# A plain first step in the second half of a key/value projection, latents' norm at other products, loads on another queue, half heads in the last attention units

## The edit

Step 15, the first of the second half, becomes a plain step of eight products as step 0 is, so the projection has 212 products in place of 211. GpSimd makes the second half's sums of weights during that step, each after the split of the plain weights; the fourth sum is made into another block. The copies of a plain step's results move from VectorE to ScalarE. The latents' loads begin at step 1, and the norm and transposes of one batch are spread over four steps. The loads of the latents for the queries (`load_xT`) are issued by ScalarE's queue. In the last units the output projection advances by seven half heads per slot in place of a list of 3 or 4 heads, SyncE issues the chunk loads ahead of the store of the attention, and the split of the next unit's queries stands earlier.

```diff
-PLAIN = 8
-SEQ = [(0, None)] * PLAIN
+PLAIN = (0, NT)
+Q = range(10, 18)
+SEQ = []
+for _k in range(STEPS):
+    if _k in PLAIN:
+        SEQ += [(_k, o) for o in Q]
+    else:
+        if _k - 1 in PLAIN:
+            SEQ.append((_k, P1))
+        SEQ += [(_k, P2), (_k, P6), (_k, P5), (_k, P7)]
+        if _k + 1 < STEPS and _k + 1 not in PLAIN:
+            SEQ.append((_k + 1, P1))
+        SEQ += [(_k, P4), (_k, P3)]
...
-W_AT = {_p + d: n for n, d in enumerate((1, 4, 6, 7, 9, 10, 12))}
-SUM_AT = {_p - 12: 0, _p + 2: 1, _p + 5: 2, _p + 7: 3}
-X0 = 2
+W_SUMS = (P6, P5, P7, P4)
+_q, _p = POS[NT, Q[0]], POS[NT - 1, P1]
+PLAIN_AT = {0: (0, 2), 1: (0, 3), _p + 2: (1, 0), _p + 5: (1, 1), _q: (1, 2), _q + 2: (1, 3)}
+SPLIT_AT = {6: (0, 0), 8: (0, 1), 9: (0, 2), 10: (0, 3), _q + 6: (1, 0), _q + 8: (1, 1), _q + 9: (1, 2), _q + 10: (1, 3)}
+POOL_SUM_AT = {5: (0, T4), _q + 1: (1, T3), _q + 3: (1, T2), _q + 5: (1, T1), _q + 7: (1, T4)}
+X0 = 1
...
-HEADS_AT = {OUT0 + 1 + n: c for n, c in enumerate((3, 3, 4, 3, 4, 3, 4, 4))}
+PARTS = 7
...
 # GpSimd
-                if o == P6 and 0 <= k - X0 < B:
-                    latent_rstd(k - X0)
+                if o == P2 and 0 <= k - 1 - X0 < B:
+                    latent_rstd(k - 1 - X0)
...
 # TensorE
-                if o == P4 and 0 <= k - X0 < B:
-                    turn_latents(k - X0)
+                if o == P4 and 0 <= k - 1 - X0 < B:
+                    turn_latents(k - 1 - X0)
...
 # VectorE
-                if o == P2 and 0 <= k - X0 - 1 < B:
-                    latents_lo(k - X0 - 1)
-                if o == P2 and 0 <= k - X0 < B:
+                if o == P1 and 0 <= k - 3 - X0 < B:
+                    latents_lo(k - 3 - X0)
+                if o == P3 and 0 <= k - X0 < B:
                     stats(k - X0)
-                if o == P5 and 0 <= k - X0 < B:
-                    normalise_latents(k - X0)
+                if o == P7 and 0 <= k - 1 - X0 < B:
+                    normalise_latents(k - 1 - X0)
...
 # ScalarE
+                if (k, o) == (STEPS - 1, P5):
+                    act.wait_ge(prod_done, POS[STEPS - 1, P2] + 1)
+                    for i in range(2):
+                        act.wait_ge(x_stored[i], 48 * B // 2)
+                    load_xT(0)
+                if j == PRODUCTS - 1:
+                    act.wait_ge(prod_done, POS[STEPS - 1, P5] + 1)
+                    load_xT(1)
...
 # SyncE, attention units
                 load_heads(u + AHEAD)
+                if u == OUT0 - 2:
+                    load_chunk(0)
+                    load_chunk(1)
+                if OUT0 + 1 <= u:
+                    load_chunk(u - OUT0 + 1)
                 if u >= 1:
                     if u + 1 < UNITS:
                         load_kT(u + 1)
                     store_attn(u - 1)
                     if u + 1 < UNITS:
                         load_vv(u + 1)
-                if u == OUT0 - 2:
-                    load_chunk(0)
-                    load_chunk(1)
-                if OUT0 + 1 <= u:
-                    load_chunk(u - OUT0 + 1)
...
 # TensorE, last_slot
                 def x_(j):
-                    if j < n:
-                        chunk_head((n0 + j) // R, (n0 + j) % R)
+                    if u > OUT0:
+                        part = PARTS * (u - OUT0 - 1) + j
+                        chunk_head(part // 2 // R, part // 2 % R, part % 2)
                 scores(u, 0)
                 turn_probs(u - 1, 0)
                 x_(0)
                 scores(u, 1)
+                x_(1)
                 values(u - 1, 0)
                 turn_probs(u - 1, 1)
-                x_(1)
+                x_(2)
                 scores(u, 2)
+                x_(3)
                 values(u - 1, 1)
                 turn_probs(u - 1, 2)
-                x_(2)
+                x_(4)
                 scores(u, 3)
...
                 turn_probs(u - 1, 3)
-                x_(3)
+                x_(5)
+                x_(6)
                 values(u - 1, 3)
```

More of the change, by code:

```diff
@@ L52 @@
 P1, P2, P6, P5, P7, P3, P4 = range(7)
-PLAIN = 8
-SEQ = [(0, None)] * PLAIN
[L57 to L64, removed]
+PLAIN = (0, NT)
[11 more added lines that the diff above has]
+        SEQ += [(_k, P4), (_k, P3)]
+POS = {s: j for j, s in enumerate(SEQ)}
 PRODUCTS = len(SEQ)
@@ L69, with winograd_steps @@
 PLAIN_W = (P1, P2, P1, P2, P4, P3, P4, P3)
-A11, A12, A21, A22 = range(4)
-OPS = [(0, i) for i in range(4)] + SEQ[PLAIN:]
+OPS = [s for s in SEQ if s[1] not in Q[4:]]
 OIDX = {s: i for i, s in enumerate(OPS)}
[L73 to L84, removed]
+LAST_USE = [POS[k, Q[(6, 7, 4, 5)[o - Q[0]]]] if k in PLAIN else POS[k, o] for k, o in OPS]
+def winograd_steps(k):
+    return k - (k >= NT)
+OPERAND_AT = {}
+_j = 0
+for _i, _s in enumerate(OPS):
+    if _i >= RING:
+        _j = max(_j, POS[_s] - 3, LAST_USE[_i - RING] + 1)
+        OPERAND_AT.setdefault(_j, []).append(_i)
 EVENTS = ("p1", "u2", "u3", "c11", "c22", "c12", "sum0", "norm0", "turn0", "key0", "square1", "sum1", "norm1", "turn1",
           "key1", "v1", "v0")
-FIRST = dict(c11=2, sum0=3, norm0=4, turn0=5, key0=6, square1=4, sum1=5, norm1=6, turn1=8, key1=9, c22=6, v1=7, c12=8, v0=9)
+FROM_PLAIN = dict(c11=2, sum0=3, norm0=5, turn0=6, key0=7, square1=4, sum1=5, norm1=7, turn1=8, key1=9, c22=6, v1=8, c12=8, v0=10)
 def event(name, k):
-    if k == 0:
-        return FIRST.get(name)
+    if k in PLAIN:
+        return POS[k, Q[0]] + FROM_PLAIN[name] if name in FROM_PLAIN else None
     p = lambda o: POS[k, o]
-    turn1 = POS[k + 1, P6] + 1 if k + 1 < STEPS else PRODUCTS + 1
+    turn1 = POS[k + 1, P6] + 1 if k + 1 < STEPS and k + 1 not in PLAIN else p(P3) + 3 if k + 1 < STEPS else PRODUCTS + 1
     return dict(p1=p(P1) + 1, u2=p(P6) + 1, u3=p(P7) + 1, c11=p(P6), c22=p(P7) + 1, c12=p(P3) + 1, sum0=p(P5), norm0=p(P7),
@@ L103 @@
 WHEN = {(name, event(name, k)): k for name in EVENTS for k in range(STEPS)}
-W_ORDER = (P1, P2, P6, P7, P5, P4, P3)
-W_RANK = {o: n for n, o in enumerate(W_ORDER)}
-_p = POS[NT - 1, P1]
-W_AT = {_p + d: n for n, d in enumerate((1, 4, 6, 7, 9, 10, 12))}
[L110 to L119, removed]
-SUM_AT = {_p - 12: 0, _p + 2: 1, _p + 5: 2, _p + 7: 3}
-X0 = 2
+W_PLAIN = (P1, P2, P4, P3)
+W_SUMS = (P6, P5, P7, P4)
+W_RANK = {o: n for n, o in enumerate(W_SUMS)}
+_q, _p = POS[NT, Q[0]], POS[NT - 1, P1]
+PLAIN_AT = {0: (0, 2), 1: (0, 3), _p + 2: (1, 0), _p + 5: (1, 1), _q: (1, 2), _q + 2: (1, 3)}
+SPLIT_AT = {6: (0, 0), 8: (0, 1), 9: (0, 2), 10: (0, 3), _q + 6: (1, 0), _q + 8: (1, 1), _q + 9: (1, 2), _q + 10: (1, 3)}
+T3, T2, T4, T1 = range(4)
+DVE_SUM_AT = {2: T3, 4: T2, 6: T1}
+POOL_SUM_AT = {5: (0, T4), _q + 1: (1, T3), _q + 3: (1, T2), _q + 5: (1, T1), _q + 7: (1, T4)}
+X0 = 1
 UNITS = G * B
@@ L285, in build @@
         c11_done = sem("c11_done")
+        c11_plain = sem("c11_plain")
+        c22_plain = sem("c22_plain")
+        c12_plain = sem("c12_plain")
         c22_done = sem("c22_done")
@@ L389, in a_src, with t_src, combined @@
             n = cols(k % NT)
-            if k == 0:
-                return raw[:, o // 2, (o % 2) * KC:(o % 2 + 1) * KC, 0:n]
+            if k in PLAIN:
+                m, c = divmod(o - Q[0], 2)
+                return raw[:, m, c * KC:(c + 1) * KC, 0:n]
             return {P1: raw[:, 0, 0:KC, 0:n], P2: raw[:, 0, KC:C, 0:n], P4: raw[:, 1, KC:C, 0:n],
                     P6: st[:, 1, :, 0:n], P5: st[:, 0, :, 0:n], P7: st[:, 2, :, 0:n], P3: st[:, 1, :, 0:n]}[o]
-        def w_src(n):
-            return wr[:, (0, 1, 0, 2, 0, 1, 3)[n]]
+        def t_src(n):
+            return wr[:, (0, 3, 2, 1)[n]]
+        def combined(engine, sums, copies, k):
+            if k in PLAIN:
+                engine.wait_ge(copies, PLAIN.index(k) + 1)
+            else:
+                engine.wait_ge(sums, winograd_steps(k))
         def bank_of(j):
             k, o = SEQ[j]
-            if k == 0:
-                return (BK, CHAIN[0], CK, XB[0])[j // 2]
+            if k in PLAIN:
+                return (BK, CHAIN[k % 2], CK, XB[0])[(o - Q[0]) // 2]
             return BK if o == P2 else CK if o in (P5, P3) else CHAIN[k % 2]
@@ L664, in sums @@
                 pool.wait_ge(kv_in[k % 2], kv_need(k))
-                if k >= 2:
-                    pool.wait_ge(a_lo_done, OIDX[k - 1, P5] + 1)
+                last = k - 1 if k - 1 not in PLAIN else k - 2
+                if last >= 1:
+                    pool.wait_ge(a_lo_done, OIDX[last, P5] + 1)
                 pool.tensor_tensor(st[:, 0, :, 0:n], raw[:, 1, 0:KC], raw[:, 1, KC:C], ALU.add).then_inc(s_sum, 1)
-                if k >= 2:
-                    pool.wait_ge(a_lo_done, OIDX[k - 1, P7] + 1)
+                if last >= 1:
+                    pool.wait_ge(a_lo_done, OIDX[last, P7] + 1)
                 pool.tensor_tensor(st[:, 2, :, 0:n], raw[:, 0, 0:KC], raw[:, 1, 0:KC], ALU.subtract).then_inc(s_sum, 1)
@@ L674, in second_sum @@
                 n = cols(k % NT)
-                if k >= 2:
```

(116 more changed lines are left out.)

165 lines of the change are left out of this document (68 added, 97 removed).

## The program it belongs to

```python
lat = layernorm(x)                                   # 8 x 100 x 1024
kv = concat([ctx, lat], axis=1)                      # 8 x 461 x 1024
q = rms_norm((lat @ Wq).heads(32), q_norm_w)
k = rms_norm((kv @ Wk).heads(8), k_norm_w)
v = (kv @ Wv).heads(8)
p = softmax(q @ k.T / sqrt(128))                     # 4 query heads share a key head
x = x + tanh(g_xattn) * ((p @ v).merge() @ Wo)
n = layernorm(x).reshape(800, 1024)
probs = softmax(n @ router_w.T + router_b)           # top 2 of 8 experts, gates renormalised
x = x + tanh(g_ffn) * (((n @ A.T) * gates) @ Bm) * 0.5
```

## The kernel as it stood

| | us |
|---|---|
| median of 3 runs | 1859.66 (1856.93 to 1861.34) |
| profiled execution | 1860.64 |
| its span | 1858.8 |
| PE busy | 1728.3 (93%) |
| DVE busy | 1186.1 (64%) |
| ACT busy | 921.5 (50%) |
| POOL busy | 774.1 (42%) |

### Profiler output for the unedited kernel

One profiled execution on the slowest core, in us unless ns is written; L12 is line 12 of the kernel. 1 busy time (PEld: TensorE's weight loads), 2 busy tenths in 40 slices (PEclk: granted clock), 3 DMA queues, 4 the chain that ended last, 5 costly groups with the idle time before them and its releaser, 6 DMA issues.

```text
span 1858.8 us, 26503 instructions
## 1 busy us (share of the span) xinstructions
PE 1728.3 (93%) x9276; PEld 1526.1 (82%) x9276; DVE 1186.1 (64%) x2154; ACT 921.5 (50%) x1724; POOL 774.1 (42%) x612
## 2 busy tenths in 40 slices
PE   6988899879999999999999999999988778999996
PEld 5777777568888868999999999999977678899994
DVE  7667676766766643777777777777765445355546
ACT  4444444444444422666666666666654444333421
POOL 2344444544344320666666666666654332000000
PEclk9999999989999999999999999999988889999998
DMA  4567777426556665244444444444334444656522
GB/s 181 153 196 207 207 189 213 125 79 188 159 169 154 153 198 161 77 125 126 125 127 124 124 127 130 126 124 123 112 120 134 141 132 146 240 184 219 207 99 62
DMA packets 215320, 278.14 MB, mean 150 GB/s; under 512 B 51620, under 2 KB 187620, under 8 KB 209684
## 3 DMA queue, kind: packets, MB, share of 16 engines
q1 hardware_dynamic: 215188, 276.45, 49.1%
HBM read 189.77 MB, written 86.64 MB: 149 GB/s over the span
## 4 chain that ended last, share of the span: by engine, by line
PE 75%; DVE 8%; DMA 6%; issue 3%; ACT 3%; POOL 2%; SPq 1%; DVEq 0%; ACTq 0%; POOLq 0%
PE bank L764 22%; PE bank L765 21%; PE bank L766 21%; PE bank L900 4%; DMA at_raw<-at_d 4%; PE bank L797 2%; PE bank L867 1%; POOL wr L712 1%; DVE a_lo L1440 1%; PE bank L866 1%; DMA kT_d<-kst 1%; DMA kvr<-ctxT 1%; DVE cb L1503 1%; PE bank L1052 1%; DVE w_lo L1458 1%
## 5 line engine op out<-in xcount | busy, mean ns | idle before, releaser
L746 POOL TENSOR_SCALAR pr<-pr,rr 100x461 f32<-100x461 f32 x256 | 383.0, 1501 | 346.5 <-DVE rr L1690 346.5
L764 PE MATMUL bank<-w_hi,a_hi 128*128 128x512 f32 (+1 forms) x844 | 341.1, 404 | 18.4 <-DVE a_lo L1440 11.5
L765 PE MATMUL bank<-w_lo,a_hi 128*128 128x512 f32 (+1 forms) x844 | 334.6, 396 | 0.0
L766 PE MATMUL bank<-w_hi,a_lo 128*128 128x512 f32 (+1 forms) x844 | 334.6, 396 | 0.0
L1289 ACT ACTIVATE pr<-bank,nm,rq 100x461 f32<-100x461 f32 x256 | 188.8, 737 | 127.4 <-DVE nm L1681 123.2
L1675 DVE TENSOR_REDUCE mx<-bank 100x1 f32<-100x461 f32 x256 | 160.4, 627 | 119.6 <-PE bank L766 119.6
L764 PE MATMUL bank<-xT_hi,wq_hi 128*128 128x400 f32 x512 | 202.8, 396 | 3.4 <-issue 3.4
L764 PEld LDWEIGHTS bank<-w_hi,a_hi 128*128 128x128 f32 (+1 forms) x844 | 158.7, 188 | 57.1 <-issue 16.2
L764 PE MATMUL bank<-at_hi,wo_hi 128*128 128x400 f32 x512 | 188.0, 367 | 7.1 <-DVE at_lo L1706 4.3
L766 PEld LDWEIGHTS bank<-w_hi,a_lo 128*128 128x128 f32 (+1 forms) x844 | 158.3, 188 | 39.1 <-issue 0.9
L765 PEld LDWEIGHTS bank<-w_lo,a_hi 128*128 128x128 f32 (+1 forms) x844 | 158.5, 188 | 35.7 <-issue 0.7
(11 more groups left out here) (138 smaller groups left out, 3636.4 us busy)
## 6 DMA issues: line engine op xcount, KB each, us to landing
wo_raw<-Wo SPq DMA_DIRECT2D x32, 1024.0 KB, 5.3
kT_d<-kst SPq DMA_DIRECT2D x56, 512.0 KB, 5.2
v_d<-vst SPq DMA_DIRECT2D x56, 512.0 KB
at_raw<-at_d SPq DMA_DIRECT2D x32, 800.0 KB, 7.3
kT<-kT_d SPq DMA_DIRECT2D x64, 361.0 KB, 4.7
kvr<-ctxT SPq DMA_DIRECT2D x21, 1024.0 KB, 8.0
wq_raw<-Wq SPq DMA_DIRECT2D x32, 512.0 KB, 5.9
vv<-v_d SPq DMA_DIRECT2D x64, 240.0 KB
```

The source lines that it names most:

```text
L746: pool.tensor_scalar(pr[0:NQ, u % 2, i], pr[0:NQ, u % 2, i], rr[0:NQ, i:i + 1], None, ALU.mult).then_inc(p_done, 1)
L764: pe.matmul(o, lh, rh, start=start, stop=False, skip_group_check=more)
L765: pe.matmul(o, lh, rl, start=False, stop=False, skip_group_check=more)
L766: return pe.matmul(o, ll, rh, start=False, stop=stop, skip_group_check=more)
```

## Timing with the edit

Change in run time: -1.7%.

The kernel after takes 1824.5 us (median of 4 runs, 1823.98 to 1825.13) against 1858.3 us for the kernel before in the same series, a ratio of 0.9829 with a 95% interval of 0.9814 to 0.9845. The prediction was 1802 us with a range of 1776 to 1830, so the time lies inside the range, and the gain of 33.8 us is 0.60 of the 56 us forecast from 1858.3.

The account below looks back on a forecast made before the run. The prediction took TensorE to set the pace, with the change acting in its gaps. Its terms, 15 + 12 + 4 + 30 = 61 us, were discounted to 58, giving 1802 us, range 1776 to 1830.

Parts of the forecast that it names:

- Last units: Attention's last units: chunk loads issued a slot earlier and half heads filling gaps between scores gain about 30 us.
- half back: In the last units, half of some 65 us lost in the stage returns: about 30 us.
- Latents: Projection, 150 to 200 us: norm spread over four steps removes most waits for normalised keys, about 15 us.
- the latents' parts collide elsewhere: Risk in the projection: the spread latents' work collides elsewhere; with late sums and held-up queues, about 1875 us.
- Halves: Start of second half, 350 to 390 us: a plain step hides GpSimd's weight sums, about 12 us gained.
- the 8 us: Waiting still left at the half boundary, since the four sums fill GpSimd for the whole step: some 8 us.
- Queries: Queries: second latents' load on ScalarE's queue ends a 3.4 us wait and lands the last keys' store sooner, about 4 us.
- the keys' store would land sooner: At the queries, moving the latents' load to ScalarE's queue speeds the last keys' store; part of about 4 us.

## Looking back

### Why the prediction was right in direction, and too large

**The main cause is the order of the loads in the last units.** With the chunk loads put back behind the store of the attention, and all else as after, the kernel took 1861.55 us: the whole gain from 1858.3 to 1824.5 us was gone. That order alone, made in the kernel before, gave 1833.05 against 1856.89 us. Of the 32.1 us that the last units gained it brought 24.3. Before, SyncE stood at the store of the attention of one unit until that unit's last copy, at the end of the next slot, and the chunk load stood behind it in its list. The load was issued in the slot whose own operands it brought (at 1411.75 us for the slot that began at 1411.08), and such a load took 9.2 us to land. After, the load for the next slot's operands is the first thing behind that point (issued at 1408.71 us in the slot from 1408.19 on, for the one from 1424.66 on). ScalarE's waits for these loads within the units, 21.9 us, are gone, and with them most of TensorE's waits for the probabilities that ScalarE and VectorE split behind them (32.4 us before, 12.8 after): 8 slots took 134.8 us in place of 166.9.

**Last units: about 30 us were forecast, and 32.1 us came by unit 63, 34.4 by the end.** The step held, and its mechanism too: the loads no longer stood behind a store that is ready only at a slot's end. That the size came out so close is in part luck, since "half back" of the time lost was a guess and not worked out. The half heads matter as a second part. With whole heads in unequal numbers the kernel took 1837.21 us, 12.7 more; without the early loads they bring nothing, since the kernel with half heads and late loads was no faster than the one before. Their 12.7 us hold only beside the earlier split of the queries and the earlier copy of the attention, which came with them: the kernel before with nothing but its chunk loads moved took 1833.05 us, less than the one with whole heads and everything else of the change. Half heads and these two moves together brought 7.8 us of the last units' 32.1; what each of the two moves does was not tested. Part of the gain is the clock: from 1400 to 1450 us PE was granted 0.86 of 2.4 GHz with 10.2 us idle before, and 1.00 with 5.2 us idle after; what is left of the hole are mostly shorter waits for the split probabilities and for GpSimd's scaling of them, 12.8 and 7.2 us from 1350 to 1560 us.

**Latents: 15 us were forecast, and steps 2 to 9 gained 21.0 us, of which steps 9 to 14 lost 6.1 again.** Spreading a batch's norm over four steps ended the wait for the keys' norm: those steps took 23.3 to 24.6 us before and 20.9 us after, with TensorE busy 50.00 of 50 us from 150 to 200 us. The size was in the prediction's own numbers: it read the 50 us as two and a half steps, but they are 2.1 steps of 23.9 us, and 6.2 us lost in them make 3.0 us per step and 20.7 in seven. That this is the latents' placement and not the new order on VectorE is seen from a kernel in which another change to VectorE's list was undone (its sum of c12, one block of a step's result, put back in front of the keys' norms and sums): its latents' steps also took 20.9 us. The loss behind step 9 is for the most part step 12, 29.0 us in place of 25.7. Steps 10 and 11 are 1.0 and 0.9 us longer than before too, and not so with c12 in front, but then step 12 is 30.9 us, so the c12 order cost only 0.7 us between steps 9 and 14. In step 12 TensorE waits 7.03 us for the keys' norm, behind a wait of ScalarE for the keys' store. ScalarE, before and then after:

```profile
300.36 0.69 ACT L1145 ACTIVATE kst<-bank,wqk 128x512 fp32r<-128x512 f32 x1 [3.01 <-DMA kT_d<-kst]
```

```profile
286.48 0.69 ACT L1151 ACTIVATE kst<-bank,wqk 128x512 fp32r<-128x512 f32 x1 [8.86 <-DMA kT_d<-kst]
```

That store was issued at 268.81 us, 3.3 us behind the first of the four loads of the second half's weights (265.48), and took 17.6 us to land; before, it was issued 9.5 us behind them (288.55 against 279.01) and took 11.7 us. SyncE issues these loads only when all latents are stored, and one product later in its list than before. So the later latents, which won the 21.0 us, seem to have moved the weights' loads onto a store that ScalarE needs; the prediction named "the latents' parts collide elsewhere" among its risks. The traces show this coincidence, and no run tested it.

**Halves: 12 us were forecast, and 1.0 us was lost.** This is the step that failed (counted from step 13 it lost 1.6 us). It said that eight products hide the sums of the weights, with some 8 us lost in waiting in place of 23; the 8 us were an allowance without a working. From 318 to 440 us TensorE was idle 17.0 us before and the clock of 0.93 cost some 8.5 us (0.07 of 122); after, it is idle 15.4 us, and the clock of 0.94 costs some 7.3 us. So 22.7 us are still lost in place of 25.5, and the 2.8 us won pay for the added product of 12 matmuls at 0.23 us, 2.8 us, and no more. Most of the loss lies from 370 to 410 us: 11.5 us idle (5.35 + 6.18) and some 6.8 us of clock (0.83 of full speed over 40 us). What the forecast missed is that the plain step turned a wait for the first weights into a chain of waits: the plain weights must be split first, and the sums are all made behind that, within 33 us (352.9 to 386.3), where before the first of them was made two steps ahead of the others and four sums of 25.3 us were spread over 82 us. GpSimd's sums take 24.8 us in that step, and the keys' powers and the operands' sums stand among them; the splits on ScalarE and VectorE follow, and TensorE's bank copies stand behind the splits. With the sums cut to 8 of 512 columns the kernel took 1812.69 us and the stretch from step 14 to 17 took 69.0 in place of 81.3 us (80.3 before); with the splits cut alike, 1815.09 us and 71.8 us. Either one cut gives back 9.5 to 12.3 us of the stretch, so the wait belongs to both; that they lie in series is read from the lists, and no kernel had both cut.

**Queries: 4 us were forecast, and 1.3 us was lost.** TensorE's wait of 3.4 us for the second latents' load went, as said, but the one before it, for the last keys, grew from 3.2 to 6.3 us. The forecast that the keys' store would land sooner was wrong: ScalarE waited 13.2 us for that store in place of 7.7 us while the two loads were in flight. The Trainium skill, in "DMA: Bandwidth & Descriptors", section "Issuing engines are not separate DMA queues", says that transfers run on the same 16 engines and interleave, whichever engine issued them. This trace agrees: SyncE's store of the keys took 20.5 us to land with the latents' loads on ScalarE's queue and 15.1 us with them on SyncE's own, and the stretch was no shorter (67.8 and 66.5 us; 67.0 us in another kernel with the loads of before, so 0.8 to 1.3 us longer).

**Not forecast: 11.2 us lost in the steady steps of the second half.** The prediction took those steps to be untouched. VectorE's sum of c12 had moved one place back, so the keys' sum came one operation earlier, and GpSimd's next sum of operands (`st`) then began 0.02 us ahead of the VectorE subtraction that splits an operand (`a_lo`), which took 1.80 in place of 0.69 us. With that one operation put back the kernel took 1815.13 us, 9.4 less, and the steps 20.2 us in place of 21.3; the whole 11.2 us came back there, and 2.1 us were lost again at the half. The longer `a_lo` is seen directly in the trace; that GpSimd's operation held it up is read from their starts. The Trainium skill, in "SBUF — State Buffer", section "Who interferes with whom", says that a VectorE instruction with two SBUF inputs contends with a GpSimd instruction that reads SBUF, that the port pair which they share is an exclusive lock, and that the order of issue decides which of them is held up. By that rule `a_lo`, at 522.20, waits for `st`, which runs from 522.18 to 523.46; the trace agrees, with an `a_lo` 1.11 us longer. With c12 in front, `a_lo` starts 0.57 us before `st` and takes 0.69 us.

The terms were 15 + 12 + 4 + 30 = 61 us; measured between the traces they were about 15 (21.0 and 0.6 less 6.1), -1.0, -1.3 and 34.4, and -11.2 that had no term, which with 0.2 from the other units gives the 36.6 us. The time stayed in the range because the largest term held.

### What to carry to other kernels

In a list that one queue works off in order, put a load whose condition is already met ahead of a store that waits for the end of the current stage: here that was worth 23.8 us in the kernel before and 37 us in the kernel with half heads, which suffers more from late loads (1861.55 against 1824.5 us). A plain start that postpones the need for derived operands gains only if the engines that derive them have room in it; add up their whole lists for that step, not only the operation moved. When a large load moves, look at which stores it now travels beside: in step 12 a store that ScalarE waits for took 17.6 us in place of 11.7. After moving any operation of VectorE, look at the steps that the change was not about: a steady step that got 1.1 us longer cost a third of the gain.

### What the hardware showed that was not expected

A shift of one VectorE operation of 0.68 us cost 1.12 us in every steady step, and the trace shows why it may: an operation of VectorE then began 0.02 us behind one of GpSimd and lasted 1.80 us, where with a start 0.57 us ahead of it it lasted 0.69 us. And the same late load hurt the new schedule more: with seven half heads per slot, the earlier split of the queries and late loads, ScalarE waited 37.3 us for the chunks, against 21.9 us in the kernel before, and the slots were up to 24.1 us in place of 23.6. Which of the parts does it was not tested.
